# Latent attention scores: the causal mask written first, once per score bank

### What is the reference?

```python
q_blhd = jnp.einsum('bld,dhk->blhk', x_bld, Wq)            # H = 16 heads of 64
latent_bll = jnp.einsum('bld,dc->blc', x_bld, Wkv_down)    # 32 latent columns
k_blhd = jnp.einsum('blc,chk->blhk', latent_bll, Wk_up)
v_blhd = jnp.einsum('blc,chk->blhk', latent_bll, Wv_up)
attn = jnp.einsum('bqhd,bkhd->bhqk', q_blhd, k_blhd) / jnp.sqrt(HD)
mask = (jnp.arange(l)[None, :] <= jnp.arange(l)[:, None])[None, None]
attn = jax.nn.softmax(jnp.where(mask, attn, neg_inf), axis=-1)
y_blhd = jnp.einsum('bhqk,bkhd->bqhd', attn, v_blhd)
return jnp.einsum('bqhd,hdo->bqo', y_blhd, Wout)
```

### Which lines change?

The mask product comes first in a pack and covers the last 128 columns of all of its heads; it starts the accumulation. The score products follow, all of them adding to the bank, and the last one ends the accumulation and signals.

```diff
             if pack >= self.SBANKS:
 
                 pe.wait_ge(self.exp.sem, self.heads_through(pack - self.SBANKS + 1))
+            nc.tensor.matmul(bank[:, :, qb * P:(qb + 1) * P], m.identb[:, :], bc(m.causal[:, :], 1, j1 - j0), start=True, stop=False,
+                             skip_group_check=True)
             for j in range(j0, j1):
-                nc.tensor.matmul(bank[:, j - j0, :], self.qS[:, (b * NG + g) % 2, j, qb * P:(qb + 1) * P], self.latS[:, b, 0:(qb + 1) * P],
-                                 start=True, stop=False, skip_group_check=True)
-                last = nc.tensor.matmul(bank[:, j - j0, qb * P:(qb + 1) * P], m.identb[:, :], m.causal[:, :], start=False, stop=True,
-                                        skip_group_check=True)
+                last = nc.tensor.matmul(bank[:, j - j0, :], self.qS[:, (b * NG + g) % 2, j, qb * P:(qb + 1) * P], self.latS[:, b, 0:(qb + 1) * P],
+                                        start=False, stop=(j == j1 - 1), skip_group_check=True)
             last.then_inc(self.scores.sem, 1)
```

### What did one profiled run look like?

The page is one execution under the profiler, slowest core; times in us unless marked ns, Lnnn a source line. Parts: engine busy times, 40 slices in busy tenths (PEclk is TensorE's granted clock), DMA queues, the critical chain, the costliest instruction groups (busy, mean ns, idle before and its releaser), DMA issues. The chain is left out here.

```text
span 452.5 us, 11414 instructions; the slowest of 8 cores (447.1 to 452.5 us)
## 1 busy us (share of the span) xinstructions
PE 382.0 (84%) x3691; PEld 286.8 (63%) x3691; DVE 225.0 (50%) x682; ACT 245.2 (54%) x876; POOL 160.5 (35%) x224
## 2 busy tenths in 40 slices
PE   4997569988996999699887739896979999989996
PEld 3973355656865676565565527554658888777675
DVE  2114546665556467455776284555532433454354
ACT  1225347887766788567672222565416754866322
POOL 5214104867544456526863020252203111332020
PEclk9799656999999999689989969995997999999999
DMA  7930003122255264121000000000000000000000
GB/s 171 182 111 1 1 17 76 32 65 49 48 140 141 54 187 106 32 54 41 3 1 1 1 1 1 1 3 1 2 1 3 2 1 3 3 3 1 1 25 23
DMA packets 20536, 18.01 MB, mean 40 GB/s; under 512 B 7552, under 2 KB 15552, under 8 KB 20224
## 3 DMA queue, kind: packets, MB, share of 16 engines
q1 hardware_dynamic: 17600, 13.10, 12.7%
q10 hardware_dynamic: 2880, 4.19, 2.9%
HBM read 7.32 MB, written 2.62 MB: 22 GB/s over the span
## 5 line engine op out<-in xcount | busy, mean ns | idle before, releaser
L1476 POOL TENSOR_TENSOR latent_p<-latent_p,latent_rinv 128x512 f32<-128x512 f32 (+1 forms) x96 | 83.7, 900 | 80.8 <-DVE latent_rinv L1344 80.8
L1419 ACT ACTIVATE latent_p<-bank,latent_nmax 128x128 f32<-128x128 f32 (+3 forms) x128 | 67.4, 540 | 18.6 <-DVE latent_nmax L1339 18.1
L1339 DVE TENSOR_REDUCE latent_nmax<-bank 128x1 f32<-128x384 f32 (+3 forms) x88 | 54.5, 636 | 26.4 <-PE bank L1553 25.9
L1551 PE MATMUL bank<-latent_stack,q_stack 128*128 128x128 f32 (+3 forms) x128 | 53.2, 466 | 16.8 <-ACT latent_p L1419 7.6
L1795 POOL TENSOR_TENSOR local_p<-local_p,local_rinv 128x256 f32<-128x256 f32 x32 | 19.8, 619 | 84.6 <-DVE local_rinv L1843 83.9
L1563 PE MATMUL bank<-ident,latent_p 128*128 128x128 f32 x320 | 45.0, 283 | 4.9 <-POOL latent_p L1476 3.1
L1943 ACT ACTIVATE local_p<-bank,local_nmax 128x65 f32<-128x65 f32 x128 | 38.6, 325 | 11.5 <-DVE local_nmax L1838 11.5
L1427 ACT COPY latent_pT<-bank 128x512 f32<-128x512 f32 x56 | 32.4, 593 | 21.9 <-PE bank L1563 21.5
L1551 PEld LDWEIGHTS bank<-latent_stack,q_stack 128*128 128x128 f32 x128 | 27.4, 216 | 26.5 <-issue 26.2
L1563 PEld LDWEIGHTS bank<-ident,latent_p 128*128 128x128 f32 x320 | 36.5, 147 | 7.8 <-issue 7.5
L371 PE MATMUL bank<-expert_w,moe_xnT 128*128 128x512 f32 x64 | 34.3, 629 | 3.0 <-DVE x_res L236 1.5
(11 more groups left out here) (238 smaller groups left out, 751.2 us busy)
## 6 DMA issues: line engine op xcount, KB each, us to landing
q_stack<-q_high SPq DMA_DIRECT2D x56, 64.0 KB, 2.0
q_stack<-q_low SPq DMA_DIRECT2D x56, 64.0 KB, 2.0
Wqk<-in_L_attn_w_qkv SPq DMA_DIRECT2D x2, 512.0 KB
products_per_g<-fold_buf ACTq DMA_DIRECT2D x1, 1024.0 KB, 5.3
rows_per_h<-products_per_g ACTq DMA_DIRECT2D x1, 1024.0 KB, 6.2
products_per_h<-fold_buf ACTq DMA_DIRECT2D x1, 1024.0 KB, 4.2
x_res<-in_L_attn_x_bld SPq DMA_DIRECT2D x2, 256.0 KB, 4.4
expert_w<-in_L_ffn_expert_w SPq DMA_DIRECT2D x1, 512.0 KB, 6.9
```

What stands on the lines that cost most here:

```text
L1339: nc.vector.tensor_reduce(self.nmax[:, u % 2, j0:j1], self.scored(u, beat), AX.X, ALU.max, negate=True).then_inc(self.mx.sem, 1)
L1419: nc.scalar.activation(self.p[:, u % self.PBUFS, j, 0:n], self.scored(u, beat)[:, j - j0, :], ACT.Exp, bias=self.nmax[:, u % 2, j:j + 1], ...
L1476: last = nc.gpsimd.tensor_tensor(pu, pu, bc(self.rinv[:, u % 4, j:j + 2], 2, end - start), ALU.mult)
L1551: nc.tensor.matmul(bank[:, j - j0, :], self.qS[:, (b * NG + g) % 2, j, qb * P:(qb + 1) * P], self.latS[:, b, 0:(qb + 1) * P], start=True, ...
```

### How long did it take before?

| | before |
|---|---|
| median of 3 timed runs | 456.64 us (455.65 to 458.41) |
| profiled execution, slowest core (core 4) | span 452.5 us; cores 447.1 to 452.5 us |
| busy over the span | PE 382.0 us (84%), PEld 286.8, ACT 245.2, DVE 225.0, POOL 160.5 |
| latent scores, L1551 | 128 products, 59.9 to 231.8 us, 53.2 us busy |
| latent masks, L1553 | 128 products, 60.2 to 232.4 us, 30.4 us busy |

### Faster or slower?

Faster: a run takes 1.1% less time than it did.

| | before | after |
|---|---|---|
| first comparison, median | 456.44 us (455.65 to 458.41, 4 runs) | 451.20 us (450.79 to 451.85, 4 runs) |
| ratio after to before | | 0.9894, 95% interval 0.9866 to 0.9923 |
| profiled execution, slowest core | 452.5 us | 449.4 us |
| busy over the span | PE 382.0, PEld 286.8 us | PE 376.0, PEld 283.7 us |

The kernel is 1.1% faster, about 5 us, where 454.5 us (about 2 us faster) had been forecast. The time is that of the slowest of eight cores, and single executions of the kernel before scatter: 452.6 to 458.2 us over 26 executions beside the first experiments.

The account below looks back on a forecast made before the run. The prediction took TensorE to pace the latent attention. Bank savings of 8 x 0.10 + 16 x 0.12 = 2.7 us, about three quarters (2.1 us) passed on, gave 454.5 us, range 451.8 to 457.5.

Parts of the forecast that it names:

- What bounds the kernel: Latent attention: TensorE paces the kernel, busy 35.75 us in a typical 40 us at full granted clock.
- The size of the work: Score banks of two and four heads: 40 of 128 mask products go, saving 2.7 us of TensorE in all.
- a four-head bank: 8 score banks of four heads: TensorE time falls from 0.76 us to 0.66 us each.
- a two-head bank: 16 score banks of two heads: TensorE time falls from 0.50 us to 0.38 us each.
- The price of a score in a row: Scores following one another in a bank: 0.12 us each, bounded by transposes of 128 columns with own weight loads.
- What of the work reaches the end: Latent stage: about three quarters of TensorE's saving passes on, 2.1 us, as other engines lag in places.
- One-head banks: 64 score banks of one head: only the order of mask and score changes, with no saving counted.
- the strongest way to a slower kernel: 64 one-head banks: weight loads exposed behind the mask cost 0.1 us each, 3.7 us more net, about 460 us; slower, chance 0.11.
- a sum of work stood for the whole time: Latent stage: savings of 8 x 0.10 + 16 x 0.12 = 2.7 us, 2.1 us passed on, gave 454.5 us.
- a stage mean: Latent stage: TensorE taken as busy nine tenths of the stage.

Follow-up runs that it names:

- the second profile: Profile of the changed kernel run once more, unchanged, with more rounds against the kernel before; 450.37 us against 456.08 us, ratio 0.9893.
- the kernels with 128 or 152 mask products: 128: the kernel before (455.74 us) or with only the order changed (453.73 us); 152: the changed kernel with one-head masks in two products (452.02 us).
- the kernels with 88 mask products: The changed kernel (450.85 us), the kernel before with the merged mask behind the scores (453.01 us), the changed kernel with one-head order undone (451.14 us).

### Why was the prediction wrong: the work was sized nearly right, the waits and the clock behind it were left out?

**Main cause.** The gain lies in the 24 banks of two and four heads, where one mask product ahead of the scores replaces 2 or 4: with the order of the other 64 banks put back, the ratio to before stayed at 0.9889 (0.9864 to 0.9915), against 0.9894 and 0.9893 for the whole change. Of about 4.9 us, the average core brings 2.9 us (450.44 to 447.55 us, over 53 and 10 executions) and the narrower spread of the slowest core over it 1.6 us (3.53 to 1.93 us); of the remaining 0.4 us, 0.1 us is time outside the cores' spans and the rest the difference between medians and means. Removed work is worth about 2.0 us of it, as the forecast had it; the other part comes with a shorter wait for copies, with less time at the low clock behind it, and with cores that end closer together.

**What bounds the kernel, right.** The prediction took TensorE as the pace of the latent stage. Removing TensorE time there made the stage shorter, and nothing behind the stage's barrier changed: from the start of the last bank's last product to the end the mean is 220.7 us before and 220.8 us after.

**The size of the work, a fifth too high.** It priced a four-head bank at 0.10 us and a two-head bank at 0.12 us of saving, 2.7 us in all. In the traces they are 0.08 to 0.14 and 0.087 us, about 2.2 us in all. The price of a score in a row, 0.12 us, held: four of them took 0.48 us.

**What of the work reaches the end: right in us, and partly by luck.** The prediction passed on three quarters of its 2.7 us, which it wrote as 2.1 us (it is 2.0). In the two groups of heads where the clock never fell and no copy was waited for, the gain was 0.50 us (44.58 to 44.08 us); eight such groups would give 2.0 us. That is nine tenths of the 2.2 us measured on TensorE: the sum was too high, the share too low, and the two errors cancel. Over all executions the same comes out: if each core's span is split by its mean granted clock, the average core is 2.1 us shorter at full clock (418.2 to 416.1 us) and loses 0.8 us less to the low one (32.3 to 31.5 us).

**One-head banks, right.** It took their order as free, and named their weight loads, exposed behind a short mask product at 0.1 us a bank, as the strongest way to a slower kernel (460 us). Their cost on TensorE did not move on the mean (34 banks measured), and undoing their order left the time at 451.14 us. That way to a slower kernel had no ground.

**The step that failed: a sum of work stood for the whole time.** The forecast of 454.5 us, and its range down to 451.8 us, held waits and clock fixed. Neither was. In the sixth and seventh group the stage gained 2.46 us in the first profile and 3.15 us in the second, where the work is worth about 0.5 us. There TensorE waits for the copies of the query stack, 1.72 us before and 0.94 us after on the mean of eight cores (0.86 us in the second profile), and behind that wait the granted clock fell to 1.2 GHz for 3.4 to 10.2 us on four of eight cores before, on two after and on none in the second profile. That this idle time brings the low clock was tested: with the kernel before and its TensorE kept busy there, all eight cores of the profile kept 2.4 GHz, the seventh group was 1.44 us shorter and the spread was 2.46 us against 3.82 us on the same chip (the added products took back 1.21 us ahead of it, and the time, 0.9981 of before, was not clearly lower). By span times the missing share of the clock, over all executions, the slowest core loses 35.7 us before and 32.3 us after; with TensorE kept busy in that wait it still loses 35.6 us, against 36.2 us on the same chip, so that this stretch alone doesn't make the slowest core.

The wait itself is longer before because its last copies land later. In the kernels with 128 or 152 mask products a transfer of 16 KB of the program's own instructions starts between 2.6 us ahead and 1.0 us behind the issue of the last copy, on every core of four profiles, and the slowest of the last four copies takes 2.6 to 3.7 us to land. In the kernels with 88 mask products it starts over 6 us ahead, on every core of four profiles, and the copies take 2.0 us (2.4 us on one core). Both the wait (up to 2.89 us) and the clock behind it (0.57 over 12 us) stood in the trace of before; the prediction had read a stage mean instead.

It is not all gain: groups 4 and 5 together lost 1.28 us of clock before and 1.92 us after, and were 0.35 us longer.

**The second half of that step: the slowest of eight cores.** The prediction sized an average core. The metric takes the slowest, and it moved by more. How little the two go together is seen with the merged mask put behind the scores: the average core gained 2.7 us, nearly the 2.9 us of the whole change, but its spread stayed at 3.82 us and the time at 453.0 us, 2.2 us above the changed kernel.

**What stays open.** That the transfer of instructions moves away from the copies because the program has 40 products fewer ahead of it is argued from the eight profiles and was not tested by moving it alone, and so is what it is worth: with the one-head masks split the copies landed late too (2.7 to 3.4 us), yet the mean wait was 0.87 us. Why the spread is 1.9 us in the changed kernel and 2.3 us with the one-head order undone, but 3.4 to 3.8 us in the kernels with the order alone changed, with the merged mask behind, and with the one-head masks split (each from 6 to 11 executions, with errors of 0.3 to 0.5 us), is not explained: the merged-behind kernel's profiled execution lost as little clock in groups 6 and 7 as the changed one (0.64 us each). And with the order alone changed the average core gained 1.6 us while TensorE's banks cost the same or 0.04 us more. So it is shown that the banks of two and four heads, with one mask product ahead of the scores, make the gain; the split of the part beyond 2 us between wait, clock and spread is shown for the clock's mechanism only, and its amounts rest on comparing traces.

### What carries over to other kernels?

One product over all heads of a bank in place of one each saves a little for each product gone (0.03 us where one product was split in two, 0.09 us where two became one), though no column goes. When a small change acts ahead of a place where TensorE waits for a DMA, price that place by itself: look core by core for waits of 1 to 3 us that are followed by a stretch of low clock: in the profile of before the three slowest cores (451.6 to 452.5 us) all had one of 6.8 to 10.2 us. Look too at what else the DMA queues carry beside the copies that are waited for, the program's own instructions included. With eight cores, forecast the slowest one, and take before's scatter over executions as a part of the gain that can be won.

### What did the runs show of the hardware that was not expected?

- At the wait for the seventh group's query stack, the seven profiles without added products have 56 cores. All six with a wait of 2.0 to 2.9 us fell to half clock around it (from 1.3 us before its end to 1.1 us after), for 3.4 to 10.2 us; of the 50 with a shorter wait, of 0.5 to 1.7 us, eight fell, all with waits of 0.5 to 1.1 us. With the wait filled by thrown-away products none of eight fell.
- A transfer of 16 KB of the program's own instructions beside small copies was seen with landing times of 2.6 to 3.7 us for the slowest copy, against 2.0 to 2.4 us without it.
- A mask product of 64 columns in place of half of one of 128 costs 0.02 to 0.04 us of TensorE by itself. A score of 128 columns costs 0.12 us behind another score and 0.15 us ahead of a mask (from its start to the mask's), with 0.04 us from the mask to the next score.
- In the same kernel the spans of eight cores with the same work differ by 5 us (447.1 to 452.5 us before), and two kernels with the same average core differ by 2 us in the time that counts.
